# ScalarE's function tables loaded by hand, and four operations of the tile's schedule moved

## What was changed

Before, the compiler set each table load of ScalarE ahead of the instruction that needs another table. Now the program loads them itself: one table set for Exp and Ln, one for SiLU. In the general schedule the gate's SiLU moves from unit 84 (unit 20 of its own tile) to unit 48 of the tile before; the router's SiLU moves from 84 to 77, which is unit 13, where the input's SiLU of another tile stands, and shares its table. Product, copy and convolution of the last two blocks of the input stand one unit later, the second block's copy one unit earlier.

```diff
--- before.py
+++ after.py
@@ -49,11 +49,11 @@
 
 PREP = dict(
     pe_turn=(-16, -14), act_turn=(-15, -13),
-    pe_in=(-13, -7, -1, 5), act_in=(-11, -5, 1, 7), pe_conv=((-10, -9), (-4, -3), (2, 3), (8, 9)),
-    keep_in=(-9, -3, 3, 9), act_xs=(-7, -1, 5, 11), silu_x=13,
+    pe_in=(-13, -7, -1, 6), act_in=(-11, -5, 2, 8), pe_conv=((-10, -9), (-4, -3), (3, 4), (9, 10)),
+    keep_in=(-9, -3, 4, 10), act_xs=(-7, -2, 6, 12), silu_x=13,
     pe_bc=(18, 19), act_bc=21, store_bc=22, load_c=23, load_b=60, sel=(58, 62, 87, 95, 99, 103, 107, 111, 115),
     pe_dt=((14, 15), (23, 24), (30, 31), (37, 38)), abs=(16, 26, 33, 40), exp=(17, 27, 34, 41),
-    pe_res=(27, 30, 33, 36), act_res=(29, 32, 35, 38), silu_g=84, keep_r=24,
+    pe_res=(27, 30, 33, 36), act_res=(29, 32, 35, 38), silu_g=48, keep_r=24,
     ln=44, rest=((36, 37), (52, 53)), add_e=(30, 42), add_rest=(38, 54), add_ln=(44, 44), u=(48, 48, 60, 61),
     rep=(50, 63, 79, 95))
 
@@ -80,7 +80,7 @@
 
 POST = dict(
     load=-13, pe_out=(10, 11, 12, 13, 16, 17, 19, 20), dve_z=(15, 22), stats=(24, 42), pow=(27, 49), z2=30, x1=32,
-    store_x1=35, hid=57, store_hid=59, pe_ht=(60, 63), act_ht=(62, 65), pe_w1=(66, 67), raw=70, silu=84, pe_w2=87,
+    store_x1=35, hid=57, store_hid=59, pe_ht=(60, 63), act_ht=(62, 65), pe_w1=(66, 67), raw=70, silu=77, pe_w2=87,
     act_lg=89, store_lg=90)
 HEAD_AT = 30
 LOAD_NORM = 32
@@ -165,6 +165,16 @@
     one = KC * DFF
     return (flat[:, 0:one].rearrange("p (k f) -> p k f", k=KC), flat[:, one:2 * one].rearrange("p (k f) -> p k f", k=KC),
             flat[:, 2 * one:].rearrange("p (k f) -> p k f", k=FC))
+
+
+def exp_and_ln_tables(act):
+
+    act.preload_act_table_set("natural_log_exp_and_others")
+
+
+def silu_tables(act):
+
+    act.preload_act_table_set("silu_and_others")
 
 
 def atleast(eng, sem, value):
@@ -811,11 +821,16 @@
                                 atleast(act, s_wo, 2 * (i - 1))
                             act.copy(gate[:, par, m, :], residual_bank(i, m)).then_inc(s_rese, 1)
                     if t == at_slots["silu_x"]:
+                        silu_tables(act)
                         act.wait_ge(s_free, NU * i + use("xs", DC - 1) + 1)
                         act.activation(xs[:], xs[:], ACT.Silu).then_inc(s_xs, 1)
+                        if isinstance(i, int) and i < 3:
+                            exp_and_ln_tables(act)
                     if t == at_slots["silu_g"]:
+                        silu_tables(act)
                         act.wait_ge(s_rese, DC * i + DC)
                         act.activation(gate[:, par], gate[:, par], ACT.Silu).then_inc(s_sg, 1)
+                        exp_and_ln_tables(act)
                     if t == at_slots["act_bc"]:
                         act.wait_ge(s_pp, NU * i + use("bc") + 1)
                         atleast(act, d_bcs, 16 * i)
@@ -915,8 +930,11 @@
                         act.wait_ge(s_rh, j + 1)
                         act.copy(ht[:, 0, :], po[:]).then_inc(s_raw, 1)
                     if t == POST["silu"]:
+                        if isinstance(j, int) and j >= TILES - 3:
+                            silu_tables(act)
                         act.wait_ge(s_raw, j + 1)
                         act.activation(ht[:, 0, :], ht[:, 0, :], ACT.Silu).then_inc(s_rs, 1)
+                        exp_and_ln_tables(act)
                     if t == POST["act_lg"]:
                         act.wait_ge(s_w2, j + 1)
                         act.copy(ht[0:E, 1, :], po[0:E, :]).then_inc(s_lg, 1)
```

## The computation

```
xr = rmsnorm(layernorm(x)) @ W_in;  xs, res = split(xr)
xs = silu(causal_conv4(xs) + conv_b)
dt, B, C = split(xs @ W_x);  dt = softplus(dt @ W_dt)
h[t] = exp(-exp(A_log) * dt) * h[t-1] + dt * B * xs      # 512 channels x 16 states
y = sum over states (h * C) * silu(res)
x = x + layernorm(x' + y @ W_out)                        # x' = layernorm(x)
router_logits = silu(layernorm(x) @ router_w1) @ router_w2
```

## The kernel as it stood

| | before |
|---|---|
| median of 3 runs, us | 2147.48 (2144.09 to 2147.91) |
| the profiled execution, us | 2150.28 |
| its span, us | 2148.6 |
| VectorE (DVE) busy | 1880.4 us, 88% |
| GpSimd (POOL) busy | 1774.9 us, 83% |
| TensorE (PE) busy | 1666.5 us, 78% |
| ScalarE (ACT) busy | 1403.6 us, 65% |
| mean granted TensorE clock | 0.858 |

### Its profile

How to read it: one execution, slowest core, us unless ns; L and a number is a source line. 1 busy time by engine, 2 the same in 40 slices (tenths; PEclk the granted TensorE clock), 3 DMA queues, 4 the chain that set the end, 5 groups by cost and what they waited for, 6 DMA issues and landing times. The chain is left out here.

```text
span 2148.6 us, 23146 instructions
## 1 busy us (share of the span) xinstructions
PE 1666.5 (78%) x5620; PEld 644.7 (30%) x5620; DVE 1880.4 (88%) x2069; ACT 1403.6 (65%) x2505; POOL 1774.9 (83%) x748
## 2 busy tenths in 40 slices
PE   7777879788787979798879797978888885652790
PEld 3322323232232323232323232323232231211790
DVE  6477999999999999999999999999999999998221
ACT  2665677867686877777777777776868685542221
POOL 4275899999898989898999999999999998960556
PEclk9997989889898979898989898989989896655895
DMA  6673366566666574747475656666566566418742
GB/s 230 151 193 95 88 139 156 136 156 146 148 149 157 119 173 113 173 113 171 116 161 137 148 144 142 163 135 155 135 151 154 137 144 152 95 62 294 233 86 64
DMA packets 202060, 312.08 MB, mean 145 GB/s; under 512 B 31680, under 2 KB 99010, under 8 KB 201952
## 3 DMA queue, kind: packets, MB, share of 16 engines
q1 hardware_dynamic: 181424, 247.65, 44.6%
q0 software_dynamic: 19888, 62.32, 14.7%
q10 hardware_dynamic: 640, 1.05, 0.2%
HBM read 85.24 MB, written 39.60 MB: 58 GB/s over the span
## 5 line engine op out<-in xcount | busy, mean ns | idle before, releaser
L1311 POOL TENSOR_TENSOR room<-room 128x2048 f32<-128x2048 f32 x256 | 1168.8, 4576 | 177.4 <-ACT carry L926 176.5
L1089 DVE TENSOR_TENSOR_SCAN room<-pa,carry,room 128x512 f32<-128x512 f32 x1024 | 1242.0, 1267 | 69.6 <-ACT pa L933 63.3
L933 ACT ACTIVATE pa<-room,neg_a 128x512 f32<-128x512 f32 x1024 | 695.0, 688 | 308.5 <-DVE room L1089 299.6
L577 PE MATMUL py<-room,blk 128*32 128x512 f32 x2048 | 337.9, 732 | 145.5 <-DVE gate L1095 84.5
L1075 DVE TENSOR_TENSOR room<-room,pb 128x2048 f32<-128x2048 f32 x192 | 434.8, 2265 | 0.6 <-DMA room<-du 0.6
L1304 POOL TENSOR_TENSOR room<-room,b_rep 128x2048 f32<-128x2048 f32 x64 | 290.6, 4541 | 4.6 <-DVE room L1089 3.4
L641 PE MATMUL pp<-xs,w_dtx 128*128 128x512 f32 x512 | 248.8, 620 | 16.9 <-DVE du L1015 10.5
L650 PE MATMUL pb<-bc,sel_b 32*128 32x512 f32 x288 | 197.8, 772 | 71.6 <-DVE room L1075 71.6
L605 PE MATMUL pp<-xsp,w_conv 128*128 128x512 f32 x512 | 242.1, 606 | 5.9 <-ACT xsp L800 5.8
L597 PE MATMUL pp<-xnt,w_in 128*128 128x512 f32 x256 | 177.5, 832 | 77.4 <-ACT xs L807 59.0
L577 PEld LDWEIGHTS py<-room,blk 128*32 128x32 f32 x2048 | 44.5, 117 | 343.0 <-issue 206.6
(11 more groups left out here) (196 smaller groups left out, 1807.5 us busy)
## 6 DMA issues: line engine op xcount, KB each, us to landing
room<-du SPq DMA_DIRECT2D x1016, 128.0 KB, 2.4
du<-du POOLq DMA_DIRECT2D x56, 512.0 KB, 5.5
room<-in_L_ffn_w_dram SPq DMA_DIRECT2D x39, 512.0 KB, 7.8
room<-bc_scratch SPq DMA_DIRECT2D x64, 256.0 KB, 4.8
du<-late POOLq DMA_DIRECT2D x28, 512.0 KB, 5.4
combine_scratch<-zeros SPq DMA_DIRECT2D x16, 520.0 KB, 9.4
xt<-in_L_attn_x_dram SPq DMA_DIRECT2D x16, 512.0 KB, 3.8
b_rep<-bc_scratch SPq DMA_DIRECT2D x64, 128.0 KB, 4.8
```

The lines of the kernel that those rows point to most:

```text
L577: mm = pe.matmul(py[32 * j:32 * j + 32, :], blk[:], h[:, quad % 4, j, :], start=(g == 0), stop=(g == 3), tile_position=(0, 32 * j))
L933: act.activation(pa[:, decay_bank(t), :], rep[:, c % 2, t % 4, 0, :], ACT.Exp, scale=neg_a[:, a_column(t):a_column(t) + 1]).then_inc(s_exp, 1)
L1089: v.tensor_tensor_scan(h[:, quad % 4, t % 4, :], pa[:, decay_bank(t), :], bq[:, quad % 2, t % 4, :], carry[:, par, t:t + 1], ALU.mult, ALU ...
L1311: pool.tensor_tensor(h[:, quad % 4], h[:, quad % 4], c_rep[:, par, quad % 4, :].unsqueeze(1).broadcast_to((P, 4, T)), ALU.mult).then_inc(s ...
```

## On the chip

The kernel now needs 1.4% more time.

| | before | after |
|---|---|---|
| median, us | 2147.69 (2144.09 to 2149.54) | 2177.82 (2170.61 to 2183.01) |
| ratio to before, 95% interval | | 1.0142 (1.012 to 1.0163) |
| the profiled execution, us | 2150.28 | 2170.61 |
| its span, us | 2148.6 | 2168.9 |
| VectorE busy, us | 1880.4 | 1885.1 |

The account below looks back on a forecast made before the run. VectorE was taken to set the pace, so ScalarE savings pay only where VectorE waits: 2147.5 - 6.6 (logarithm's wait) - 3 (first two tiles) + 0.5 (moved SiLUs), about 2138 us, range 2123 to 2149 us.

Parts of the forecast that it names:

- 0 to 1 us in all: Gate's SiLU at unit 48 (block about 4.5 us, no longer than the logarithm's) and router's at unit 13: 0 to 1 us lost.
- The loads: ScalarE: the logarithm's table load and the exponential's behind it go, two of about six per tile, 1.28 us each, some 36 us.
- The wait of 0.47 us at the logarithm: VectorE's wait at the logarithm in each tile, the loads' own, goes: 14 x 0.47 = 6.6 us won.
- The two waits counted as belonging together: VectorE's 2.23 us at the tile's start and 0.99 us about 26 us later: quicker ScalarE only lengthens GpSimd waits; nothing counted.
- The first two tiles: Order there is serial; some three loads leave the way to the first scan: about 3 us won.
- the 9.6 us that the prediction counted as won: Gains at the logarithm's wait, 6.6 us, and in the first two tiles, about 3 us.
- The router's SiLU beside the input's: Adds some 0.6 us to unit 13, inside the stretch where GpSimd works without a gap; should cost nothing.
- The strongest way to the other side: Later copy before unit 13's SiLUs costs VectorE 1.5 us, GpSimd hides 0.99; unit 48 costs 0.5: 14 us lost, 2152 us; slower 0.12.

## Afterwards

### Why the prediction was wrong

The kernel took 2177.8 us where 2138 us were forecast, 1.42% slower than before instead of 0.45% faster.

**The main cause is the move of the gate's SiLU to unit 48.** The prediction counted 0 to 1 us in all for it and the router's, because its block of 4.5 us with two table loads is no longer than the logarithm's block had been and falls at the same place within a quad. That step failed. With everything else of the change kept and this SiLU alone back at its old unit, the kernel took 2138.69 us, 0.9953 of the kernel before; with the change whole it is 1.0142. So the move costs 0.0189 of 2148 us, about 40 us. The step was too small even by its own comparison: the logarithm's block, of that length and place, made VectorE wait 0.47 us a tile, counted as 6.6 us won where it goes, and the SiLU's block makes it wait 0.38 us, 5.3 us over fourteen tiles. And the comparison looked only at VectorE's wait directly behind the block. It didn't ask what else stands there in ScalarE's order: the copies of the next tile's turned input, in units 49 and 51, for which TensorE waits.

**The 40 us come in two parts.**
- About 14 us at the SiLU itself. TensorE turns the next tile's input in two halves; the second waits 3.97 us for the copy behind the block (0.38 before). The product that follows starts 10.0 us after the first half (7.9 before), and ScalarE, in order, waits 1.91 us for it (0.58 before). VectorE loses 0.38 us at the block and 0.60 us behind it: 0.98 us in 14 tiles are 13.7 us. With TensorE's clock held up elsewhere, as told next, the kernel still took 1.0019 of the time before, against 0.9953 with this SiLU back: 14 us.
- About 26 us some forty units later. In units 22 to 24 TensorE has 0.73 and 1.16 us without work, its granted clock falls from 1.00 to the level of 0.50, and the three products behind the second gap take 9.0 us together; before, with gaps of 0.46 and 1.16 us, they took 5.7 us at full clock. The last of them is the product for dt, 5.51 us for eight matmuls against 3.70. ScalarE waits 3.53 us for it (0.23 before) ahead of the next decays, and VectorE 1.84 us for those. With three extra matmuls in these gaps, which nothing reads, the clock stayed at 1.00, the wait went, and the time fell from 1.0142 to 1.0019 of that before, 26 us.

The Trainium skill, "TensorE: Matmul & The Clock Gate", section "HAM oscillation — how this bites in real kernels", tells of a loop in which TensorE's wait for a transfer in each turn lowers its clock, so that each turn starts slow. The trace agrees in that the fall returns turn after turn, here behind waits for GpSimd and VectorE: from the seventh to the fifteenth tile of the profiled execution each has the wait of 1.84 us (1.92 in the last) and takes 116.0 to 116.1 us (115.3 the last), and the five tiles ahead of them took 112.6 to 114.6 us.

**What stays open** is why the clock falls so early in nearly every tile with this SiLU moved. The fall itself is not new with the move. Taking out the loads alone had lengthened TensorE's first gap in some tiles: from the third tile to the fifteenth it was 0.22 to 0.51 us in the kernel before, whose product for dt was never slowed there, and 0.70 to 0.75 us wherever the product was slowed, in any of the kernels. With the tables by hand and nothing moved the product was slowed in three of fourteen tiles, with all but the gate's SiLU moved in nine. In most of these the slow stretch began only with the product for dt, and VectorE lost 0.2 to 0.3 us; it lost 1.84 us or a little more only where the two products ahead were slow too. The same gaps also stood in tiles whose clock stayed at 1.00 (0.72 and 1.16 us with the gate's SiLU back). So the gaps are needed, as filling them shows, and what sets the moment of the fall was not isolated. Nor was it tested whether the block at unit 48 brings on the early fall or the place that it left empty in unit 20, shortly ahead of the gaps.

**The loads.** Two of about six loads a tile go, which came true (106 loads before, 72 after). The wait of 0.47 us at the logarithm went, but not all of the 6.6 us counted for it stayed won: from 270 to 1800 us VectorE's idle time fell from 50.1 to 46.4 us with tables by hand alone, and to 44.7 us with the router's move besides. The Trainium skill, "ScalarE: Activation LUTs", section "Table sets: the hidden batching unit", says that one set holds both Ln and Exp; the trace agrees, no load stands at the logarithm any more. The Trainium skill, "ScalarE: Activation LUTs", section "What ACT_TABLE_LOAD costs", gives some 1283 ns for the load and 1380 ns for a drain with it. The load agrees, 1283 ns; of a drain the rows show nothing, the SiLU starts 1.29 us after its load and the next load 1.93 us after that, and here the measurement decides.

**The two waits counted as belonging together**, ScalarE's at the tile's start and GpSimd's about 26 us later, did: in the tile looked at with tables by hand alone they became three waits for GpSimd of 3.14 us together, before they were 3.22. To count nothing there was right.

**The first two tiles** were mis-sized: 3 us counted, 9.1 won at the second tile's third gate product with tables by hand alone (325.7 us, 334.8 before). Between 60 and 150 us there were ten table loads before and four after, at a time when one chain of work runs through ScalarE; six loads of 1.28 us are 7.7 us. The kernel with tables by hand alone won 8.9 us in the median, near the 9.6 us that the prediction counted as won. That is partly luck: the wait at the logarithm was counted too high and the first two tiles too low.

**The router's SiLU beside the input's** was counted as free, and was: with it moved alone, the ratio is 0.9953, with neither SiLU moved 0.9954. It lengthens the block at unit 13 and VectorE waits 0.99 us behind it, but a wait of 1.11 us for GpSimd in the same stretch goes.

**The strongest way to the other side** came to 14 us lost, half of it in the wrong place: 1.5 us a tile by the later copy ahead of the block at unit 13, of which GpSimd would hide 0.99. With the copies back at their old units the kernel took 2182.06 us, 1.0148 of the time before (1.0124 to 1.0172), as with them moved. The other half, 0.5 us a tile at unit 48, had the right place at too low a price: 0.98 us there, and 1.84 us behind it where the clock fell early.

### What to carry to other kernels

A block on an engine that works in order is priced by what stands behind it in that engine's order, and by who waits for that, not by the one buffer that it is known to feed. Where TensorE sits between two engines that wait for each other, a gap can cost far more than it adds: here gaps of 0.73 and 1.16 us stood where 0.46 and 1.16 had been, the clock fell, and the next three products took 9.0 us instead of 5.7. A few idle matmuls put into the gaps are a cheap test of it. When several moves come with one change, run each alone: here two were free, one won 9 us and one lost 40.

### What the runs showed that was not expected

Once the clock had fallen early in a tile, it did so in each one behind it up to the fifteenth, in all three kernels with the gate's SiLU moved and the gaps left open. With the gate's SiLU moved and the router's back, the tiles of the profile took 113.7 us in the second tile, 116.2 in the third, and then 116.03 to 116.08 for eleven tiles on end; in the profile of the whole change the tiles settle at 116.0 to 116.1 us only from the seventh on. The sooner a profile settled, the longer it took: 2170.61 us with the wait of 1.84 us in nine tiles (the whole change), 2180.44 with it in eleven (the copies back), 2183.09 with it in thirteen (the router's SiLU back). With the gate's SiLU at its old unit the same early fall came in two tiles of one profile and in one of another, and did not stay. Why it stays was not tested. Three matmuls a tile that do nothing took 26 us off the kernel.
